# Attention and expert block: TensorE takes scores and context two units at a time

## What was changed

Two units are taken together: first the scores of units u+3 and u+4, then the context of u and u+1, then the side work of both. Before the loop three units of scores are made and not four. The other engines' programs are as they were; `CTX` and `SUM` remain one bank each.

```diff
-AHEAD = 4
+AHEAD = 3
...
                 for b in range(B):
                     n = 2 * g + b
-                    for u in range(NU):
-                        if u + AHEAD < NU:
-                            scores(n, g, b, u + AHEAD)
-                        elif b == 0:
-                            scores(n + 1, g, 1, u + AHEAD - NU)
-                        elif not last:
-                            scores(n + 1, g + 1, 0, u + AHEAD - NU)
-                        context(n, g, b, u)
-                        side(n, g, b, u, first, last)
+                    for u in range(0, NU, 2):
+                        for ahead in (u + AHEAD, u + AHEAD + 1):
+                            if ahead < NU:
+                                scores(n, g, b, ahead)
+                            elif b == 0:
+                                scores(n + 1, g, 1, ahead - NU)
+                            elif not last:
+                                scores(n + 1, g + 1, 0, ahead - NU)
+                        for i in range(2):
+                            context(n, g, b, u + i)
+                        for i in range(2):
+                            side(n, g, b, u + i, first, last)
```

## The computation

```python
# attention: 32 heads of 64, 8 key/value groups (4 heads each), rotary embedding, ALiBi, cap at 30, causal
q = rope(ln(x) @ Wq); k = rope(ln(x) @ Wk); v = ln(x) @ Wv
s = (q @ k.T + alibi) / 8
s = 30 * tanh(s / 30)
p = softmax(where(causal, s, -inf))
x = x + ln(p @ v @ Wo + bo)
# experts: top 2 of 8 (inner 176) and a shared one (inner 704) with a sigmoid gate
x = x + ln(experts(ln(x)))
```

## Where the time went without the edit

| what | value |
|---|---|
| span of the profiled execution | 1352.8 us |
| time of the same execution | 1354.57 us |
| mean granted TensorE clock | 0.972 |
| TensorE matmuls busy | 1270.9 us, 94% |
| VectorE busy | 888.9 us, 66% |
| ScalarE busy | 767.8 us, 57% |
| GpSimd busy | 607.6 us, 45% |
| idle of TensorE before row sums of chunk 0, until the split (CTl, L1244) | 22.0 us, 13 times |

### Its profile

The page is one execution under the profiler, slowest core; times in us unless marked ns, Lnnn a source line. Parts: engine busy times, 40 slices in busy tenths (PEclk is TensorE's granted clock), DMA queues, the critical chain, the costliest instruction groups (busy, mean ns, idle before and its releaser), DMA issues.

```text
span 1352.8 us, 20738 instructions
## 1 busy us (share of the span) xinstructions
PE 1270.9 (94%) x6448; PEld 823.4 (61%) x6448; DVE 888.9 (66%) x1378; ACT 767.8 (57%) x976; POOL 607.6 (45%) x550
## 2 busy tenths in 40 slices
PE   5979999999999999999999999999778899999997
PEld 4745556555555655655555555555435788888886
DVE  7737577575757758567685766757677855455454
ACT  4465666567566576666766666666663544243333
POOL 2446555556546575555666556556551420000000
PEclk9989999899899999999999999999988999999998
DMA  4683350514325052250523405134111210000000
GB/s 151 235 269 87 87 126 8 133 28 106 75 57 132 2 130 60 72 118 14 132 47 86 112 20 132 35 91 94 63 55 35 72 47 16 1 1 16 0 16 16
DMA packets 56518, 100.68 MB, mean 74 GB/s; under 512 B 25449, under 2 KB 31977, under 8 KB 56073
## 3 DMA queue, kind: packets, MB, share of 16 engines
q1 hardware_dynamic: 56475, 100.14, 29.0%
HBM read 34.89 MB, written 14.81 MB: 37 GB/s over the span
## 4 chain that ended last, share of the span: by engine, by line
PE 66%; DVE 20%; issue 9%; SPq 2%; DMA 1%; ACT 1%; DVEq 0%; POOL 0%; ACTq 0%
PE PS L457 22%; PE PS L588 16%; PE PS L569 10%; PE PS L570 7%; PE PS L716 6%; PE PS L605 4%; DVE ts L1174 3%; DVE EO L1181 2%; DVE EO L1173 2%; DVE ST L1189 1%; DVE stats L1127 1%; DVE sumf L1256 1%; DVE EO L1180 1%; SPq L366 1%; DVE CTh L1242 1%
## 5 line engine op out<-in xcount | busy, mean ns | idle before, releaser
L871 ACT ACTIVATE PR<-PS 128x1024 f32<-128x1024 f32 (+1 forms) x320 | 300.0, 937 | 166.2 <-PE PS L570 137.5
L588 PE MATMUL PS<-PR,VS 128*64 128x512 f32 (+3 forms) x1536 | 326.3, 518 | 1.8 <-ACT CX L885 1.8
L891 ACT ACTIVATE PR<-PR 128x1024 f32<-128x1024 f32 (+1 forms) x320 | 311.2, 972 | 0.0
L569 PE MATMUL PS<-QSa,KKa 128*128 128x512 f32 (+3 forms) x768 | 288.4, 383 | 7.6 <-ACT PR L871 6.5
L1031 POOL TENSOR_SCALAR_AFFINE_SELECT PR<-PR 128x256 f32<-128x256 f32 x256 | 139.4, 561 | 300.2 <-ACT PR L891 299.6
L570 PE MATMUL PS<-QSb,KKb 68*128 68x512 f32 (+3 forms) x768 | 260.3, 355 | 0.0
L569 PEld LDWEIGHTS PS<-QSa,KKa 128*128 128x128 f32 x768 | 150.0, 195 | 172.7 <-ACT PR L871 83.6
L457 PE MATMUL PS<-XTh,WF 128*128 (+1 forms) x528 | 179.3, 400 | 3.8 <-DVE yacc L1445 1.8
L1040 POOL TENSOR_TENSOR sumf<-sumf,PR 128x1024 f32<-128x1024 f32 x64 | 152.4, 2381 | 10.6 <-POOL sumf L1040 8.6
L570 PEld LDWEIGHTS PS<-QSb,KKb 68*128 68x128 f32 x768 | 151.0, 197 | 10.0
L588 PEld LDWEIGHTS PS<-PR,VS 128*64 128x64 f32 x1536 | 82.6, 136 | 109.9 <-issue 69.4
(11 more groups left out here) (138 smaller groups left out, 2146.6 us busy)
## 6 DMA issues: line engine op xcount, KB each, us to landing
QSa<-ST SPq DMA_DIRECT2D x256, 128.0 KB, 2.4
QSb<-ST SPq DMA_DIRECT2D x128, 128.0 KB, 2.5
KKa<-ks_scratch SPq DMA_DIRECT2D x64, 128.0 KB
WFr<-in_wf SPq DMA_DIRECT2D x17, 384.0 KB, 3.1
ks_scratch<-ST SPq DMA_DIRECT2D x6, 1024.0 KB, 4.2
v_scratch<-V SPq DMA_DIRECT2D x2, 2048.0 KB, 7.8
KKb<-ks_scratch SPq DMA_DIRECT2D x32, 128.0 KB
VS<-v_scratch SPq DMA_DIRECT2D x16, 256.0 KB, 3.3
```

Of the source, the lines that this page charges most:

```text
L569: pe.matmul(dst, KKa[b][:, keys], QSa[:, 2 * p + hh, q], start=True, stop=False)
L588: mm = pe.matmul(CTX[DH * hh:DH * (hh + 1), s0 % CH:s0 % CH + w], VS[b][:, t, :], PR[:, u % NP, col:col + w], start=v in CHUNK_START, stop ...
L871: act.activation(PR[:, u % NP, 0:w], SC[:, u % 2, 0:w], ACT.Tanh, scale=1.0 / (CAP * DH ** 0.5)).then_inc(tanh_done, 1)
L891: act.activation(PR[:, u % NP, 0:w], PR[:, u % NP, 0:w], ACT.Exp, scale=CAP).then_inc(exp_done, 1)
```

## Expected

TensorE's stream and a wait for VectorE once a step bound the attention; 2.6 and 0.9 us added, 1.8 saved, at most 1.7 net a step, up to 25 us over 15 or so steps: 1362 us, 80% between 1338 and 1378.

## Timing with the edit

Change in run time: +5.3%.

The changed kernel took 1415.6 us (median of 4 runs, 1410.31 to 1419.86), the kernel before 1345.97 us beside it: a ratio of 1.0526, 95% interval 1.0474 to 1.0578. One of the four runs of the kernel before, 1364.21 us, lies over 1.5% above the fastest and is left out of the ratio. The profiled execution took 1417.12 us, with a span of 1415.4 us (1352.8 before) and a mean granted TensorE clock of 0.933 (0.972 before). The profiled execution of the kernel before was 8.6 us longer than the median beside it, so the two traces lie 62.6 us apart and the medians 69.6.

A forecast was written before the change was run, and what follows sets the result against it.

The forecast's parts named there:

- The path: Attention loop: TensorE's own stream bounds it, plus one wait a step for VectorE, gapless from first query rotation to split.
- The way to a faster kernel that the prediction allowed for: Second pass: VectorE's chain collides less with GpSimd, ends 2 to 3 us sooner; 1335 us; chance of faster 0.23.
- The longer stop: Second pass, before chunk 0's row sums: TensorE's 1.72 us stop for VectorE's split grows by about 2.6 us.
- The bank wait: Context of unit 3 waits until ScalarE has copied the bank out: an estimated 0.9 us a pass.
- The switches: TensorE, scores to context and back: about 0.18 us a round trip, ten fewer per step, 1.8 us saved a step.
- The sum: Per step: 2.6 and 0.9 us added, 1.8 saved, 1.7 net at most; up to 25 us over 15 or so steps.

## Looking back

### Why the prediction was wrong

It named the right direction and the right two waits, and gave 1362 us, at most 1378; it was 1415.6. The steps:

- **The path.** TensorE's stream bounds the attention, and once a step it stops for VectorE, whose chain runs nearly without a gap from the first query rotation to the split. This held: from the first rotation to the row sums it was 20.3 us before (570.08 to 590.40 us) and 20.4 us after (538.64 to 559.06 us), though TensorE had less work in between. The way to a faster kernel that the prediction allowed for, a chain 2 to 3 us shorter beside GpSimd, did not come.
- **The longer stop.** Forecast: 2.6 us more a step, the bank wait of that pass included, so 4.3 us. Measured: 0.76 us for the bank and 3.86 us for the split, 4.6 us. It held.
- **The bank wait** (the context of unit 3 waits until ScalarE has copied the bank out). Forecast 0.9 us a pass, measured 0.76. All these waits grew from 1.8 to 31.3 us, 7.7 of it once at the start, a place for which the prediction had no term.
- **The switches.** Mis-sized: 0.18 us a round trip (from scores to context and back) was taken from the starts of scores around a context, but the context itself is also shorter beside another. One alone takes 1.01 us until the next scores, two together take 1.86 us (lines below). TensorE's work at full clock (its busy time less half of what ran at half clock) is 47 us less in the changed kernel, which over 160 round trips is 0.29 us each. That is a mean and may hold other differences of the order: with 32 of the round trips put back this work grew by 6 us, 0.20 us each.
- **The sum: "2.6 and 0.9 added, 1.8 saved, 1.7 us net at most". This step failed.** It priced a stop at its own length. The sum had no term for TensorE's clock, though the trace of before held the sign of it: the row sums behind a stop of 1.72 us took 1.77 us, and 1.03 to 1.08 elsewhere.

The lines for the switches, one context before and two together after (start us, length, line):

```profile
601.87 1.08 PE L588 MATMUL PS<-PR,VS 128*64 128x512 f32 x4
602.88 0.39 PE L569 MATMUL PS<-QSa,KKa 128*128 128x256 f32 x1
...
626.19 1.94 PE L588 MATMUL PS<-PR,VS 128*64 128x512 f32 x8
628.05 0.38 PE L569 MATMUL PS<-QSa,KKa 128*128 128x256 f32 x1
```

The main cause of the 69.6 us is the granted clock, which falls to half in TensorE's longer stop and stays there for the first 5 to 10 us of the work behind it. With 16 idle matmuls in that stop and nothing else altered the changed kernel took 1361.8 us, 54 us less, and the mean granted clock rose from 0.933 to 0.980. The order of the units is not what lowers the clock: that filled kernel is paired too, and in one execution of the unit-by-unit kernel with its stop lengthened to 4.9 us the clock was 0.931 (another execution of it had 0.964).

The account of the two profiled executions closes: waits for the split 34.6 us more, waits for the bank 29.5 us more, the clock 45 us more, TensorE's work at full clock 47 us less, together 62 us, against 62.6 us of span. Without the clock some 17 us would remain, the waits less the saved switches. That is close to the 16 us that the prediction gave, but in part by luck: its waits were some 12 us too small over 15 steps, and its saving on switches some 20 us.

That the stop grew at all follows from the order: the pairs moved a context and a block of scores out from between the queries' projection and their users, while VectorE's rotation behind it stayed as long. Between the end of that projection and the stop TensorE did five blocks of scores and five contexts before, and four of each after. Taking the split out of the way (its row sums moved two units later) only gave the stop to the next user: 37.6 us of waits for the query transfers, and 1382.0 us. Taking away the bank waits alone left 1414.9 us, since the stop grew in return and the clock stayed low. The change also cut the lead of the scores over the context; this had no run of its own, but the waits that would show it are small in the changed kernel (1.3 us of context for GpSimd's masks).

What stays open: why one stop of 1.70 us lowers the clock and another of the same length doesn't, and whether the switch costs its time for the form of the array (128 x 64 against 128 x 128) or for the type (f32 against fp32r). The prediction named the type as the difference; the kernel's matmuls differ in both, and no run separated them. The Trainium skill, page "TensorEngine Tiling (Array Packing)", section Tiling Modes, says that changing the tiling mode drains the engine. The starts of 0.32 and 0.33 us around a context, against 0.24 between scores, would fit that, but do not show it.

### What to carry to other kernels

Where TensorE is the bound, a stop costs its length and, if the granted clock falls behind it, about as much again in slower work (here 57 us of stops in the profiled execution, and 54 us got back by filling them with idle matmuls). Read the lengths of the instructions behind a stop and the clock of its windows before a stop is priced. Grouping work by kind saves switches, but it moves work across the points where another engine's chain is awaited: count what remains between the producer and every consumer of that chain. A cheap test for the clock is to fill the stop with idle matmuls; if the kernel gets faster by that, the clock was the cost. If it doesn't, the filler may have cost as much as the clock gave back: seven idle matmuls in each stop of 1.70 us of the kernel before took work at half clock from 55 to 31 us, but the kernel took 1353.2 us and not 1346.1.

### What the runs showed of the hardware that wasn't expected

- With a stop of 3.9 us in each step the granted clock was at half for 7 to 10 us each time, the end of the stop included. Stops of 1.7 us lowered it in some steps only (the row sums behind them took 1.64 us at 242 us and 1.08 us at 303 us), and 0.76 us of waiting for the bank at 615 us left it at 1.00.
- Idle matmuls that compute nothing made a kernel 54 us faster (1415.6 to 1361.8 us).
